# Expert routing: 64-byte records in the table from slot to token, own buffers for the slots and token numbers of each pair, and one wait at the end

### Which function is being tuned?

```python
h_flat = h.reshape(-1, D)                       # 4096 tokens, D = 256
probs = softmax(h_flat @ router_w)              # 8 experts
gates, idx = top_k(probs, 2)
gates = gates / gates.sum(-1, keepdims=True)
combine = zeros((N, E)).at[arange(N)[:, None], idx].add(gates)
hid = relu(einsum('nd,edf->nef', h_flat, exp_w1) + exp_b1)      # F = 1024
eout = einsum('nef,efd->ned', hid, exp_w2) + exp_b2
x = x + einsum('ned,ne->nd', eout, combine)
```

### What was edited?

The table from slot to token gets 16 numbers of 4 bytes for each slot instead of one. Every token number is written 16 times into its record; the zero fill before it and the index load behind it grow along, and the gather uses the first number of each record. Slots and token numbers have their own place for each of the four pairs, the numbers are written once at the start, and the waits between the pairs (`slots_free`, and `scattered` after each pair) are gone: one wait for all 64 DMAs stays at the end. GpSimd's loop over the pairs is written out.

```diff
+RECORD = 16
...
-eng.dma_start(k["slot_token"].rearrange("(p n) o -> p (n o)", p=P), zeros_i[:]).then_inc(stored, 16)
+eng.dma_start(k["slot_token"].rearrange("(o p n) r -> p o (n r)", p=P, o=RECORD),
+              zeros_i[:].unsqueeze(1).to_broadcast([P, RECORD, N_ROWS // P])).then_inc(stored, 16)
...
-slot_i, last_slot_i = m.sb("slot_i", [P, T2, 2], I32), m.sb("last_slot_i", [P, T2, 2], I32)
-token, last_token = m.sb("token", [P, T2], I32), m.sb("last_token", [P, T2], I32)
+slot_i = m.sb("slot_i", [P, PAIRS, T2, 2], I32)
+token = m.sb("token", [P, PAIRS, T2, RECORD], I32)
...
-def scatter(i, tiles, final=False, last_two=False):
-    slots, numbers = (last_slot_i, last_token) if final else (slot_i, token)
+def scatter(i, tiles):
     if tiles.start == 0:
         eng.wait_ge(slots_ready, i + 1)
         eng.sem_inc(passed_pool, 1)
     for t in tiles:
         for j in two:
-            eng.indirect_dma_start(k["slot_token"], bass.IndirectOffsetOnAxis(slots[:, t, j:j + 1], 0),
-                                   numbers[:, t:t + 1], None).then_inc(scattered, 16)
-    if tiles.stop == T2 and not last_two:
-        eng.wait_ge(scattered, 16 * 2 * T2 * (i + 1))
-        eng.sem_inc(slots_free, 1)
+            eng.indirect_dma_start(k["slot_token"], bass.IndirectOffsetOnAxis(slot_i[:, i, t, j:j + 1], 0),
+                                   token[:, i, t, :], None).then_inc(scattered, 16)
...
-body(step, 0, True, before=False)
-ahead_of_loop, per_pair = step.n, 4
-with eng.Fori(0, PAIRS - 2) as i:
-    step = Chain(eng, pool, ahead_of_loop + i * per_pair)
-    body(step, i + 1, True)
-    assert step.n == per_pair, step.n
-body(None, PAIRS - 1, False)
-scatter(PAIRS - 1, range(0, T2), final=True, last_two=True)
+for i in range(PAIRS):
+    body(step, i, i < PAIRS - 1, before=(i > 0))
+scatter(PAIRS - 1, range(0, T2))
 eng.wait_ge(scattered, 16 * 2 * T2 * PAIRS)
...
-if not final:
-    eng.wait_ge(slots_free, i + 1)
 eng.tensor_tensor(gap[:], top[:, 1, :], top[:, 0, :], ALU.subtract)
-eng.tensor_scalar((last_token if final else token)[:], token[:], float(T2 * P), None, ALU.add)
...
-eng.tensor_scalar(token[:], k["token_id"][:], -float(T2 * P), None, ALU.add)
+for i in range(PAIRS):
+    eng.tensor_scalar(token[:, i], k["token_id"][:].unsqueeze(2).to_broadcast([P, T2, RECORD]), float(i * T2 * P),
+                      None, ALU.add)
...
-ids = [m.sb(f"ids{h}", [P, SJ], I32) for h in two]
+ids = [m.sb(f"ids{h}", [P, SJ, RECORD], I32) for h in two]
...
-eng.dma_start(ids[h][:], k["slot_token"][ds(first_row(n), SLOTS), :].rearrange("(p j) o -> p (j o)", j=SJ)
+eng.dma_start(ids[h][:], k["slot_token"][ds(first_row(n), SLOTS), :].rearrange("(p j) r -> p j r", j=SJ)
...
-                               bass.IndirectOffsetOnAxis(ids[h][:, j:j + 1], 0)).then_inc(x_gathered[h], 16)
+                               bass.IndirectOffsetOnAxis(ids[h][:, j, 0:1], 0)).then_inc(x_gathered[h], 16)
...
-("slot_token", [N_ROWS, 1], I32), ...
+("slot_token", [N_ROWS, RECORD], I32), ...
```

More of the change, by code:

```diff
@@ L515, in stage_route @@
         rank_ps, rank_read = m.sem("rank_ps"), m.sem("rank_read")
-        slots_ready, slots_kept, slots_free = m.sem("slots_ready"), m.sem("slots_kept"), m.sem("slots_free")
+        slots_ready, slots_kept = m.sem("slots_ready"), m.sem("slots_kept")
         rows_known = m.sem("rows_known")
@@ L867, in body @@
                         if before:
-                            scatter(i - 1, range(scattered_by[n], scattered_by[n + 1]), last_two=not next)
+                            scatter(i - 1, range(scattered_by[n], scattered_by[n + 1]))
                         if next and n < 2:
@@ L954, in choose, with assign @@
                     eng.tensor_tensor(chosen[:, 0:T2, :], pick[0][:], pick[1][:], ALU.add).then_inc(chosen_ready, 1)
-                def assign(step, i, final=False):
+                def assign(step, i):
                     eng.wait_ge(gaps_stored, 16 * (i + 1))
-                    if not final:
-                        eng.wait_ge(slots_free, i + 1)
                     eng.tensor_tensor(gap[:], top[:, 1, :], top[:, 0, :], ALU.subtract)
-                    eng.tensor_scalar((last_token if final else token)[:], token[:], float(T2 * P), None, ALU.add)
                     eng.wait_ge(rank_ps, i + 1)
@@ L972, in assign @@
                     step(last)
-                    eng.tensor_copy((last_slot_i if final else slot_i)[:], slot_f[:]).then_inc(slots_ready, 1)
+                    eng.tensor_copy(slot_i[:, ds(i, 1)].rearrange("p o t j -> p (o t) j"), slot_f[:]).then_inc(slots_ready, 1)
                     eng.tensor_copy(slot_all[:, ds(i, 1), :].rearrange("p o n -> p (o n)"), slot_f[:].rearrange("p t j -> p (t j)")
@@ L1010, in _ @@
                 body(step, PAIRS - 1, False)
-                assign(step, PAIRS - 1, final=True)
+                assign(step, PAIRS - 1)
                 eng.wait_ge(rank_read, PAIRS + 1)
@@ L2355, in scratch @@
     for name, shape, dt in (
-            ("slot_token", [N_ROWS, 1], I32), ("y0", [B, S, D], F32), ("h_rows", [TOK, D], F32),
+            ("slot_token", [N_ROWS, RECORD], I32), ("y0", [B, S, D], F32), ("h_rows", [TOK, D], F32),
             ("slots", [PAIRS, P, 4 * TT], I32), ("gaps", [PAIRS, P, 2 * TT], F32),
```

### Where does the old version spend its time?

One profiled execution on the slowest core, in us unless ns is written; L12 is line 12 of the kernel. 1 busy time (PEld: TensorE's weight loads), 2 busy tenths in 40 slices (PEclk: granted clock), 3 DMA queues, 4 the chain that ended last, 5 costly groups with the idle time before them and its releaser, 6 DMA issues. The chain is left out here.

```text
span 1956.2 us, 38631 instructions
## 1 busy us (share of the span) xinstructions
PE 1587.7 (81%) x10427; PEld 1295.8 (66%) x10427; DVE 1487.3 (76%) x3402; ACT 1237.0 (63%) x2362; POOL 982.4 (50%) x731
## 2 busy tenths in 40 slices
PE   5742109999999999356649999999999999699898
PEld 3421008999999999245537777777777777488777
DVE  4763217888888887465549999999999999477776
ACT  2654305666666665144449999999999999323231
POOL 2244431111111211556459899899899898123232
PEclk9775558999999999677769999999999999799999
DMA  2578847666666665477779999999899888111210
GB/s 71 169 88 74 67 56 240 225 221 223 218 219 222 223 222 153 155 238 234 219 230 270 265 262 269 267 267 262 259 273 266 264 254 243 49 33 40 57 44 22
DMA packets 295457, 363.46 MB, mean 186 GB/s; under 512 B 74037, under 2 KB 187766, under 8 KB 294902
## 3 DMA queue, kind: packets, MB, share of 16 engines
q1 hardware_dynamic: 286294, 344.18, 63.2%
q0 software_dynamic: 9120, 18.79, 3.4%
HBM read 301.80 MB, written 61.08 MB: 186 GB/s over the span
## 5 line engine op out<-in xcount | busy, mean ns | idle before, releaser
L1910 ACT ACTIVATE att_probs<-att_negated,att_neg_max 128x512 f32<-128x512 f32 x512 | 373.1, 729 | 27.0 <-DVE att_neg_max L1957 26.9
L1966 DVE TENSOR_TENSOR att_pT_lo<-att_pT_bank,att_pT_hi 128x512 fp32r<-128x512 f32 x512 | 351.3, 686 | 0.4 <-ACT att_pT_hi L1918 0.3
L1864 PE MATMUL att_pT_bank<-kept_ident,att_probs 128*128 128x128 f32 x2048 | 308.0, 273 | 0.0
L1918 ACT CAST att_pT_hi<-att_pT_bank 128x512 fp32r<-128x512 f32 x512 | 295.7, 578 | 6.1 <-PE att_pT_bank L1864 0.2
L1185 POOL DMA_INDIRECT moe_x<-scratch_h_rows,moe_ids x78 | 91.4, 1171 | 403.0 <-DMA moe_ids<-scratch_slot_token 216.4
L1864 PEld LDWEIGHTS att_pT_bank<-kept_ident,att_probs 128*128 128x128 f32 x2048 | 256.4, 141 | 43.7 <-issue 0.7
L1855 PE MATMUL att_score_bank<-att_qk 128*128 128x512 f32 x512 | 241.6, 473 | 27.1 <-DMA att_qk<-scratch_qk_rows 24.4
L1263 ACT ACTIVATE moe_hid<-moe_up_bank,moe_b 128x256 f32<-128x256 f32 x312 | 131.1, 473 | 171.3 <-PE moe_up_bank L1221 166.7
L1876 PE MATMUL att_mix_bank<-att_pT_hi,att_v 128*33 128x512 f32 x512 | 222.2, 434 | 1.1 <-ACT att_mixed L1924 1.1
L1876 PE MATMUL att_mix_bank<-att_pT_lo,att_v 128*33 128x512 f32 x512 | 202.0, 395 | 0.0
L1235 PE MATMUL moe_down_bank<-moe_w_hi,moe_hid_hi 128*128 128x256 f32 x624 | 181.2, 290 | 23.6 <-DVE moe_hid_lo L1300 23.5
(11 more groups left out here) (351 smaller groups left out, 4236.5 us busy)
## 6 DMA issues: line engine op xcount, KB each, us to landing
moe_w<-in_L_cond_exp_w_dram SPq DMA_DIRECT2D x78, 1024.0 KB, 7.4
attention_ahead_bias<-in_fside_Bx16xSxS_dram SPq DMA_DIRECT2D x64, 1024.0 KB, 6.2
att_bias<-in_fside_Bx16xSxS_dram SPq DMA_DIRECT2D x64, 1024.0 KB, 6.1
att_qk<-scratch_qk_rows SPq DMA_DIRECT2D x384, 64.0 KB, 5.4
scratch_e_rows<-moe_out SPq DMA_DIRECT2D x39, 256.0 KB, 2.3
scratch_v_rows<-qkv_v_parts SPq DMA_DIRECT2D x8, 1056.0 KB, 9.2
att_v<-scratch_v_rows SPq DMA_DIRECT2D x128, 66.0 KB, 4.9
scratch_qk_rows<-qkv_qk_hi SPq DMA_DIRECT2D x32, 256.0 KB
```

The source lines that it names most:

```text
L1864: last = eng.transpose(pT_bank[s % 4][:, c * P:(c + 1) * P], probs[s % 4][:, c * P:(c + 1) * P], k["ident"][:])
L1910: eng.activation(probs[s % 4][:], negated[s % 4][:], ACT.Exp, bias=neg_max[s % 4][:], scale=-1.0).then_inc(probs_ready, 1)
L1918: eng.copy(pT_hi[j][:, :, t * P:(t + 1) * P], pT_bank[s % 4][:].rearrange("p (c q) -> p c q", q=P)).then_inc(pT_high, 1)
L1966: eng.tensor_tensor(pT_lo[j % 2][:, :, cols], pT_bank[s % 4][:].rearrange("p (c q) -> p c q", q=P), pT_hi[j][:, :, cols].bitcast(F32), ALU ...
```

### How fast was the old version?

| what | value |
|---|---|
| median of three runs | 1941.22 us |
| profiled execution, its own time | 1958.0 us |
| span of the profile | 1956.2 us |
| share of the span: TensorE, VectorE, ScalarE, GpSimd | 81%, 76%, 63%, 50% |
| granted TensorE clock 0:50, 200:250, 300:360 us | 0.99, 0.57, 0.96 |
| data moved 50:60 and 60:70 us | 308 and 225 GB/s |
| zero fill of the table (144 KB), issue to landing | 4.3 us |
| DMA share in 20:35 and 35:50 us | 0.24 and 0.11 |
| store of one batch's token rows (512 KB), issue to landing, median | 18.8 us |
| first index load of the expert stage issued | 285.28 us |

### What did the forecast say?

Until the expert stage, GpSimd and landing 4-byte records were taken to bound the kernel. The first gather would start near 223 us, not 287.8, 65 us less; minus 3 us for the zero fill, this gave 1879 us, range 1860 to 1905.

### What happened to the run time?

The edit saved 2.9% of the run time.

The changed kernel takes 1887.14 us (median of four runs, 1884.55 to 1889.74) against 1943.01 us beside it; the ratio is 0.9712, 95% interval 0.9675 to 0.9749. The two traces differ by 70.4 us (spans of 1956.2 and 1885.8 us), more than the medians do, for the profiled execution of the kernel before, at 1958.0 us, is longer than each of its four timed ones (1939.7 to 1949.36).

What follows compares the result with a forecast made beforehand.

Steps and rivals of the forecast that it cites:

- The wait for the table bounds the kernel until the expert stage: Before the expert stage, GpSimd and landing 4-byte records set the time, not TensorE; GpSimd waits 33.75, 25.22 and 24.33 us.
- The change removes the first two waits outright: GpSimd's 33.75 us wait after the first pair's scatters and 25.22 us after the second pair's would both disappear.
- Spaced records land as fast as they are issued: Scattered 64-byte records, each in its own place in DRAM, land about as fast as issued; some 4 us of landing.
- many records to a short piece of memory: Picture of the old scatter: many 4-byte records went to one short piece of DRAM, unlike 64-byte records in their own places.
- The last wait: GpSimd's 24.33 us wait after the last scatter stays, with some 4 us of landing and 2.5 us for the indices.
- VectorE's part on the path: VectorE has the next pair's variances at 143.81 us, so GpSimd goes on there instead of 165.46; last pair's roots at 171.6.
- The larger zero fill: Filling the table grows from 0.14 to 2.4 MB, 8 to 10 us ahead of the first x loads; 3 us taken off.
- The stages behind keep their time: The stages after the routing, from the expert stage on, take as long as before.

### Why was the prediction right, and which of its terms were mis-sized?

The main cause of the 56 us is how far apart in DRAM the records land that the routing scatters. With 64-byte records alone, all old waits kept, the kernel took 1897.75 us against 1947.81 us beside it, 50 us less; with the own buffers and the one wait alone, the records left at 4 bytes, it took 1938.31 us, 9.5 us less. The table grows with the distance, and no run took the two apart.

**The wait for the table bounds the kernel until the expert stage: right.** The prediction said that the waits of 33.8, 25.2 and 24.3 us on GpSimd are for records on their way and lie on the path. After the change the first two are gone, the third is 10.4 us, and the expert stage's first gather comes 71.1 us earlier, in a trace that is 70.4 us shorter.

**The change removes the first two waits outright: right in its outcome, but the credit belongs to the records.** With the waits kept and records of 64 bytes they cost 1.8 and 1.5 us. With the waits removed and records of 4 bytes the backlog came out elsewhere: VectorE waited 21.2 us for the landing of a 4 KB store, GpSimd 17.7 us for VectorE, and the last wait was 22.9 us.

**Spaced records land as fast as they are issued: right, and by spacing, not by length.** Writing 4 bytes per record, 64 bytes apart, gave 1892.82 us, the ratio of the whole change (0.9708 against 0.9712). From the first scatter to the expert stage's first load the kernels took 166.3 us at 4 bytes apart, 123.4 at 8, 105.7 at 16 and 106.5 at 64, all with own buffers, one execution each. The Trainium skill, in "DMA: Bandwidth & Descriptors", section Specifications, says that below 512 bytes the DMA engines do a read-modify-write. That rule alone would hold for 4 and for 64 bytes alike, and the runs show a difference that goes with the distance; whether a read-modify-write takes place here no run shows. The prediction's picture of many records to a short piece of memory fits the 4-byte records, but four 16-byte records also share 64 bytes and landed without a backlog. Whether nearness or the size of the whole table decides stays open: in all these kernels both grew together.

**The last wait: right in kind, its landing term too small.** In the last 21 us of routing before the change no engine was busy and the DMA share was 0.00, yet the semaphore came late. The Trainium skill says in "DMA: Bandwidth & Descriptors", section "Anatomy of one DMA — SWDGE (gpsimd) path", that the semaphore update waits for the receipt of the write at the target memory. The trace is in line with that, though it shows no receipts: the quiet stretch was 21 us with records 4 bytes apart and 8 us with records 64 bytes apart. Some 4 us of landing and 2.5 us for the indices had been forecast between the last scatter's end and the first gather; the first took 7.8 us, from 206.36 to the index load at 214.19, and the second 2.5. In each of the five kernels with 16 bytes or more between records the index load came 8.8 us after the last scatter's start.

**VectorE's part on the path: mis-sized.** The sum let VectorE finish the next pair's variances at 143.8 us as before, and GpSimd begin its roots only then. The variances stood at 135.7 us, 8.1 us earlier, and the roots had begun at 131.25, with the first variances, so the first scatter followed the last variance by 2.3 us and not by 4.0. The last pair's roots came at 161.55 us instead of the forecast 171.6. With 3.9 us more of waiting at the end the first gather came at 216.7 us and not at the forecast 223. Why VectorE was earlier is not shown: in the kernel before it had stood idle for 9.33 us ahead of the step, and the profile names nothing that ended this wait. A wait of 8.46 us of the same kind stands at the same step in the kernel with own buffers and 4-byte records, and none with 8 bytes or more between records, so it goes with the crowded records. The late stores (medians 16.4 and 18.8 us, then 4.3 and 3.0) are no proof of it, since this step waits for none of them.

**The larger zero fill: its cost was not separated.** 3 us were taken off. It landed in 10.6 us instead of 4.3, and VectorE's residual of the second batch came 2.2 us later (50.62 instead of 48.40). The first scatter came at 107.70 us against 108.20 before, so nothing of it is seen there; but over the eight traces that start lies anywhere from 104.2 to 111.3 us, at 110.8 us even with the 8-byte records' small fill. A cost of a few microseconds can't be read from single executions.

**The stages behind keep their time: nearly.** In the two traces they differ by 0.7 us in sum. The expert stage itself is 495.5 instead of 491.7 us long. The matmuls of its first layer take 284 to 285 ns in every kernel with 64 bytes between records and 278 to 281 in the others, and 16-byte records, with 487.5 us, gave the fastest kernel, 1879.05 us. Placing the index tiles elsewhere in SBUF did not bring it back (494.0 us). The cause was not settled.

**The total: 1879 forecast, 1887.14 measured, within the range of 1860 to 1905, with two errors that offset each other in part.** The first is the base of the subtraction: waits read from one execution of 1958.0 us were taken from a median of 1941.22 us, 16.8 us less. The second is the size of the saving: 62 us were forecast, and that execution and the one after the change differ by 70.4. Taken from its own execution, the forecast saving would have given 1896 us, 9 us too long; taken from the median it gave 8 us too short. That the total came within 8 us is in part luck. The crowded kernel has no single time: its medians were 1943.01, 1947.81 and 1963.79 us in three sets of runs, the last two on different chips, and the kernel with own buffers and 4-byte records spread from 1929 to 1947 us. The changed kernel and the one with its index tiles placed last, which ran on the last of these chips, stayed within 1884.4 to 1889.7 us. No trace of a shorter execution of the kernel before was taken, so where its 15 us lie was not seen. That the backlog of records differs in length from chip to chip and from one execution to the next would fit, but was not shown.

### What carries over to other kernels?

When an indirect scatter writes small records to DRAM, look at how far apart neighbours land before you rearrange its waits: here 16 bytes instead of 4 took the backlog away, and a wait removed with the records left dense only moved to the next store. Read the landing times of unrelated stores beside the scatter (a median of 18.8 us against 3.0 for the same 512 KB, up to 42.2); they give the backlog away. Subtract waits from the execution in which they were read, and pad no further than the runs ask for, as the longer records are filled and loaded again.

### What was not expected of the hardware?

- 4-byte scatter writes slow other traffic: stores of 512 KB from another queue took 18.8 us at the median beside them, 3.0 us once the records stood 64 bytes apart. In that time the DMA engines counted as busy (share 0.83 to 0.86 from 100 to 250 us) at only 75 to 77 GB/s.
- Neighbours 16 bytes apart landed as well as 64 bytes apart (105.7 and 106.5 us from first scatter to the expert stage's first load), and 8 bytes gave 72% of that gain in the one execution traced.
- Matmuls of one shape, at a granted clock of 1.00 in both, took 284 ns in the kernels with 64 bytes between the table's records and 279 ns with 16. Placing the index tiles elsewhere left them at 284 ns; the runs leave open what slows them.
